# A new order for the first layer of a four-layer graph network: the weighted sum one group later, setup in the second step

## The diff under test

TensorE's step becomes: projection's high part, weighted sum (first half) of the group before, projection's low part, transposes of the next group, weighted sum (second half), scores, values of all four graphs, norms. The other engines' steps are put in the matching order; ScalarE normalises two groups ahead. The constants' setup on VectorE, with the two products that it needs of TensorE, moves into the step of group 1, and the weight splits on ScalarE and GpSimd behind it. After the loop the last group's weighted sum stands by itself.

```diff
@@ TensorE
-            def l0(g, first):
+            def l0(g, setup=None):
+                first = isinstance(g, int) and g == 0
                 pe.wait_ge(hi_ready, g + 1)
                 proj_t(0, m_hi, m_lo, "hi")
+                if not first:
+                    apply_rel(g - 1, 0)
                 pe.wait_ge(lo_ready, g + 1)
                 proj_t(0, m_hi, m_lo, "lo").then_inc(S("g_done"), 1)
-                if first:
-                    pe.wait_ge(su_dve, 2)
-                else:
-                    pe.wait_ge(S("fin0"), g)
-                v0(0)
+                turn(g + 1, 5)
+                if not first:
+                    apply_rel(g - 1, 1)
+                if setup:
+                    setup()
                 pe.wait_ge(S("gt_ready"), g + 1)
                 for b in range(GB):
...
                 m.then_inc(S("rel_done"), 1)
+                if first:
+                    pe.wait_ge(su_dve, 2)
+                else:
+                    pe.wait_ge(S("fin0"), g)
+                v0(0)
                 v0(1)
-                turn(g + 1, 5)
-                pe.wait_ge(S("rel_lo_ready"), g + 1)
-                pe.wait_ge(S("v_lo_ready"), 2 * g + 1)
-                apply_rel(0)
                 pe.wait_ge(S("rel2_ready"), g + 1)
...
                 m.then_inc(S("nrm_done"), 1)
-                pe.wait_ge(S("v_lo_ready"), 2 * g + 2)
-                apply_rel(1).then_inc(S("out0_done"), 1)
...
+            def turn_adj():
+                pe.wait_ge(S("nrm_ready"), 1)
+                pe.wait_ge(su_dve, 3)
+                pe.transpose(ps[:, 7, 0:N], adj_s[:], ident[:])
+                for c in range(C):
+                    m = pe.matmul(ps[:, 7, D:2 * D], bv_rep[:, c, :], w_o[:, c, :], start=(c == 0), stop=(c == C - 1))
+                m.then_inc(su_pe, 1)
+            l0(0)
+            l0(1, turn_adj)
+            with pe.Fori(2, G) as g:
+                l0(g)
+            apply_rel(G - 1, 0)
+            apply_rel(G - 1, 1)
@@ VectorE
+            def out0(g):
                 v_lo_part(g, 1)
...
                 dve.wait_ge(S("out0_done"), g + 1)
                 dve.wait_ge(S("rnrm_ready"), g + 1)
...
+            def l0(g, stats_args, between=None):
+                if not (isinstance(g, int) and g == 0):
+                    out0(g - 1)
+                if between:
+                    between()
+                dve.wait_ge(S("rel_done"), g + 1)
+                dve.tensor_tensor(rel[:].rearrange("p (b n) -> p b n", b=GB),
...
+                stats(g + 2, *stats_args)
+                dve.wait_ge(S("v_done"), 2 * g + 2)
+                hi_part(g + 1)
+                v_lo_part(g, 0)
+                dve.wait_ge(S("rel_hi_ready"), g + 1)
+                dve.tensor_tensor(rel_lo, rel[:], f32(rel_hi), ALU.subtract).then_inc(S("rel_lo_ready"), 1)
+                lo_part(g + 1)
+                dve.wait_ge(S("nrm_done"), g + 1)
+                dve.tensor_copy(nrm[:], ps[:, 7, 0:GB]).then_inc(S("nrm_ready"), 1)
...
+            l0(1, (3, x_in, 64), setup_adj)
@@ ScalarE
             def l0(g, nxt):
-                first = isinstance(g, int) and g == 0
-                if not first:
-                    normalise(g + 1, nxt)
                 act.wait_ge(S("g_done"), g + 1)
                 act.activation(buf_a[:], ps[:, 0:2, :], ACT.Copy).then_inc(S("gt_ready"), 1)
-                if first:
-                    normalise(g + 1, nxt)
-                v_hi_part(g, 0)
+                act.wait_ge(S("rel_done"), g + 1)
+                h_part(g + 1, 5)
                 act.wait_ge(S("rel_ready"), g + 1)
                 act.activation(rel_hi, rel[:], ACT.Copy).then_inc(S("rel_hi_ready"), 1)
+                act.activation(rel2[:], rel[:], ACT.Square).then_inc(S("rel2_ready"), 1)
+                v_hi_part(g, 0)
+                if nxt is not None:
+                    normalise(g + 2, nxt)
                 v_hi_part(g, 1)
-                act.activation(rel2[:], rel[:], ACT.Square).then_inc(S("rel2_ready"), 1)
-                h_part(g + 1, 5)
-
-            l0(0, 1)
+            normalise(1, 1)
+            l0(0, 2)
+            l0(1, 3)
             act.wait_ge(w_in2, 16 * len(loads2))
```

More of the change, by code:

```diff
@@ L306, in v0, with apply_rel @@
                 m.then_inc(S("v_done"), 1)
-            def apply_rel(half):
+            def apply_rel(g, half):
+                if half == 0:
+                    pe.wait_ge(S("rel_lo_ready"), g + 1)
+                pe.wait_ge(S("v_lo_ready"), 2 * g + half + 1)
                 for b in (2 * half, 2 * half + 1):
@@ L313, in apply_rel @@
                                       skip_group_check=True)
[L314 to L325, removed]
+                if half:
+                    m.then_inc(S("out0_done"), 1)
+            def turn_adj():
[11 more added lines that the diff above has]
+            apply_rel(G - 1, 1)
             def project_qk(bank, w_hi, w_lo, name):
@@ L593, in _ @@
             stats(1, 1, x_in, 32)
[L594 to L605, removed]
-            def setup_adj():
+            def setup_adj():
+                dve.wait_ge(w_in2, 16 * len(loads2))
+                dve.wait_ge(su_pool, 1)
+                dve.tensor_scalar(maskb[:], adj_n[:], -1.0, BIG, ALU.add, ALU.mult)
+                dve.tensor_scalar(beta_i[:], ident[:], beta_c[:, 0:1], None, ALU.mult)
+                mine(dve.tensor_scalar(b3_row[:], b3_row[:], -1.0, None, ALU.add))
+                dve.tensor_scalar(bqs_c[:], bq_c[:], float(HD) ** -0.5, None, ALU.mult)
+                for c in range(C):
+                    dve.tensor_scalar(bv_rep[:, c, :], ones[:], bv_c[:, c:c + 1], None, ALU.mult)
+                dve.wait_ge(S("dis_ready"), 1)
+                mine(dve.tensor_scalar(deg_pos[:], deg[:], 0.0, None, ALU.is_gt))
+                mine(dve.tensor_tensor(dis[:], deg_pow[:], deg_pos[:], ALU.mult))
+                dve.tensor_scalar(adj_s[:], adj_n[:], dis[:, 0:1], None, ALU.mult).then_inc(su_dve, 1)
                 dve.wait_ge(su_pe, 2)
@@ L618, in v_lo_part @@
                    .then_inc(S("v_lo_ready"), 1)
[L620 to L629, removed]
-                v_lo_part(g, 1)
[L631 to L636, removed]
+            def out0(g):
+                v_lo_part(g, 1)
                 dve.wait_ge(S("out0_done"), g + 1)
@@ L642, in l0 @@
                 i.then_inc(S("fin0"), 1)
-            l0(0, (2, x_in, 48), setup_adj)
-            with dve.Fori(1, G - 2) as g:
+            def l0(g, stats_args, between=None):
[5 more added lines that the diff above has]
+                dve.tensor_tensor(rel[:].rearrange("p (b n) -> p b n", b=GB),
+                                  ps[:, 4, :].rearrange("p (b n) -> p b n", b=GB),
+                                  bc(adj_n[:], GB), ALU.mult).then_inc(S("rel_ready"), 1)
+                stats(g + 2, *stats_args)
[7 more added lines that the diff above has]
+                dve.tensor_copy(nrm[:], ps[:, 7, 0:GB]).then_inc(S("nrm_ready"), 1)
+            l0(0, (2, x_in, 48))
+            l0(1, (3, x_in, 64), setup_adj)
+            with dve.Fori(2, G - 2) as g:
                 l0(g, (g + 2, x_in, g * 16 + 48))
@@ L648, in _ @@
             l0(G - 1, (1, S("fin0"), 2))
+            out0(G - 1)
             for c in range(C):
@@ L876, in _ @@
             act.activation(o1_hi[:], w_o[:], ACT.Copy).then_inc(su_hi, 1)
-            with act.Fori(1, G - 1) as g:
-                l0(g, g + 1)
-            l0(G - 1, 0)
+            with act.Fori(2, G - 2) as g:
+                l0(g, g + 2)
+            l0(G - 2, 0)
+            l0(G - 1, None)
             def take_turned(p, j):
@@ L1085, in _ @@
             l0(0)
+            l0(1)
             pool.wait_ge(su_hi, 1)
@@ L1089, in _ @@
             pool.tensor_tensor(o1_lo[:], w_o[:], f32(o1_hi[:]), ALU.subtract).then_inc(su_lo, 1)
-            with pool.Fori(1, G) as g:
+            with pool.Fori(2, G) as g:
                 l0(g)
```

## The computation

```python
def _L0_gnn_ref(neuron_states, adjacency, Wq, Wk, Wv):
    q = jnp.einsum('bnd,ed->bne', neuron_states, Wq)
    k = jnp.einsum('bnd,ed->bne', neuron_states, Wk)
    v = jnp.einsum('bnd,ed->bne', neuron_states, Wv)
    rel = jnp.einsum('bnd,bmd->bnm', q, k)
    rel = adjacency.T[None, :, :] * rel
    rel = rel / jnp.linalg.norm(rel, axis=2, keepdims=True)
    return jnp.einsum('bnm,bmd->bnd', rel, v)
...
h = jnp.maximum(_layernorm(x, axis=-1), 0.0)
x = x + _L0_gnn_ref(h, adj, L0_gnn_Wq, L0_gnn_Wk, L0_gnn_Wv)
```

## Baseline

| what | us |
|---|---|
| time, median of 3 runs (range) | 828.34 (828.24 to 829.95) |
| the profiled execution: time, span | 829.58, 827.8 |
| TensorE busy over the span | 739.7 (89%) |
| TensorE busy in the 20 us from 120 to 140 | 19.35 |
| TensorE waits on the residual add, 0 to 230 us | 8.7 in 14 waits, longest 0.7 |
| setup on VectorE ahead of the adjacency's transpose | 19.74 to 20.94 and 22.52 to 23.19 |
| first projection of the second layer starts | 208.61 |
| granted clock of the 20 us from 220 to 240, with an idle of 3.33 in it | 0.83 |

### One profiled run, no edit

The page is one execution under the profiler, slowest core; times in us unless marked ns, Lnnn a source line. Parts: engine busy times, 40 slices in busy tenths (PEclk is TensorE's granted clock), DMA queues, the critical chain, the costliest instruction groups (busy, mean ns, idle before and its releaser), DMA issues.

```text
span 827.8 us, 18850 instructions
## 1 busy us (share of the span) xinstructions
PE 739.7 (89%) x6545; PEld 637.1 (77%) x6545; DVE 654.3 (79%) x1293; ACT 530.8 (64%) x870; POOL 542.6 (66%) x496
## 2 busy tenths in 40 slices
PE   5999999999699999999999999999687778877997
PEld 4888888888577777778777777877576667666997
DVE  4666667767878889888888888888589999977884
ACT  2655544555476776767767776777577777755662
POOL 1632323232499999999999999999545555546983
PEclk9999999999999999999999999999999999999999
DMA  6441000000000000000000000000000000001333
GB/s 221 150 132 45 0 0 0 0 0 0 1 2 0 0 0 1 0 0 0 0 0 0 0 0 0 0 0 0 0 1 0 0 0 0 0 1 51 116 113 127
DMA packets 20913, 19.94 MB, mean 24 GB/s; under 512 B 1696, under 2 KB 20768, under 8 KB 20896
## 3 DMA queue, kind: packets, MB, share of 16 engines
q1 hardware_dynamic: 20896, 19.73, 7.3%
HBM read 11.34 MB, written 8.39 MB: 24 GB/s over the span
## 4 chain that ended last, share of the span: by engine, by line
POOL 34%; issue 28%; PE 15%; DVE 15%; ACT 5%; POOLq 1%; DMA 1%; DVEq 0%; SPq 0%; ACTq 0%
POOL pr L1106 11%; PE ps L241 7%; POOL pr L1099 7%; POOL rstd L1051 4%; POOL h_lo L1058 4%; POOL xs L1062 4%; DVE sums L675 2%; PE ps L510 2%; ACT pr L889 2%; DVE st L554 2%; DVE xs L753 2%; DVE h_lo L732 2%; PE ps L334 1%; PE ps L459 1%; DVE xs L759 1%
## 5 line engine op out<-in xcount | busy, mean ns | idle before, releaser
L1099 POOL TENSOR_TENSOR pr<-wstage,mx 128x1024 f32<-128x1024 f32 x64 | 121.5, 1898 | 22.8 <-DVE mx L670 20.3
L1106 POOL TENSOR_TENSOR pr<-pr,rinv 128x1024 f32<-128x1024 f32 x64 | 120.7, 1897 | 15.5 <-DVE rinv L680 15.5
L665 DVE TENSOR_TENSOR wstage<-ps,maskb 128x1024 f32<-128x1024 f32 x64 | 77.5, 1211 | 36.2 <-PE ps L350 36.2
L836 ACT ACTIVATE xn<-xs,nmr,rstd 128x256 f32 (+1 forms) x192 | 99.4, 592 | 7.5 <-POOL nmr L1054 7.5
L884 ACT ACTIVATE pr_t<-ps 128x512 f32<-128x512 f32 x128 | 72.7, 593 | 46.1 <-PE ps L363 46.1
L675 DVE TENSOR_REDUCE sums<-pr 128x8 f32<-128x1024 f32 x64 | 78.0, 1219 | 20.8 <-ACT pr L889 20.8
L554 DVE BATCH_NORM_STATS2 st<-xs 128x6 f32 (+1 forms) x256 | 89.4, 411 | 5.1 <-DMA xs<-in_x_dram 4.2
L889 ACT ACTIVATE pr<-pr 128x1024 f32<-128x1024 f32 x64 | 67.9, 1062 | 39.1 <-POOL pr L1099 39.0
L1046 POOL TENSOR_TENSOR veps<-mv,eps_c 128x4 f32<-128x4 f32 x64 | 25.5, 399 | 97.1 <-DVE mv L561 97.1
L363 PE MATMUL ps<-ident,pr 128*128 128x128 f32 x512 | 79.3, 289 | 8.3 <-POOL pr L1106 6.9
L670 DVE TENSOR_REDUCE mx<-wstage 128x8 f32<-128x1024 f32 x64 | 78.1, 1220 | 2.2
(11 more groups left out here) (154 smaller groups left out, 2071.1 us busy)
## 6 DMA issues: line engine op xcount, KB each, us to landing
xs<-in_x_dram SPq DMA_DIRECT2D x16, 512.0 KB, 3.6
out_dram<-xs SPq DMA_DIRECT2D x15, 512.0 KB, 3.0
out_dram<-xs SPq DMA_DIRECT2D x2, 256.0 KB, 2.2
wq<-in_L_gnn_Wq_dram SPq DMA_DIRECT2D x1, 256.0 KB, 3.6
wk<-in_L_gnn_Wk_dram SPq DMA_DIRECT2D x1, 256.0 KB, 4.3
wv<-in_L_gnn_Wv_dram SPq DMA_DIRECT2D x1, 256.0 KB, 4.0
w_o<-in_L_gnn_Wo_dram SPq DMA_DIRECT2D x1, 256.0 KB, 5.5
wstage<-in_L_gnn_Wq_dram SPq DMA_DIRECT2D x1, 256.0 KB, 5.7
```

The source lines that it names most:

```text
L665: dve.tensor_tensor(sc[:, b2], ps[:, 0:R, b2 * C * N:(b2 + 1) * C * N].rearrange("p r (f n) -> p r f n", f=C), maskb[:].unsqueeze(1).unsqu ...
L836: i = act.activation(xn[:, b, :], xg(g, b, 1), ACT.Identity, bias=nmr[:, 0, b:b + 1], scale=rstd[:, 0, b:b + 1])
L1099: pool.tensor_tensor(pr[:, half, b2].rearrange("p r f n -> p (r f) n"), sc[:, b2].rearrange("p r f n -> p (r f) n"), bcol(mx[:, b2, :], N) ...
L1106: pool.tensor_tensor(t, t, bcol(rinv[:, b2, :], N), ALU.mult).then_inc(S("prob_ready"), 1)
```

## A guess before measuring

TensorE was taken to set the pace. The loop's 8.8 us saving stood against 8.9 us of costs at both ends, plus 2.5 us for the clock: 830.8 us predicted, range 826.0 to 835.5.

## Measured

Change in run time: +0.58%.

The changed kernel takes 833.41 us (median of 6 runs, 832.03 to 835.0) against 828.29 us before (6 runs, 827.57 to 829.95): the ratio is 1.0058, with a 95% interval of 1.0044 to 1.0072. It is slower by 0.6%. Its profiled execution took 833.8 us, with a span of 832.0.

What follows compares the result with a forecast made beforehand.

Steps and rivals of the forecast that it cites:

- The loop: In 14 loop steps, the residual add runs beside the scores: about 11.1 us a step, 0.63 us saved, 8.8 us altogether.
- The setup's step: In group 1, TensorE waits for the add and VectorE's setup, then does its own products: some 5.3 us above a plain step.
- The weight splits: ScalarE's weight copies now delay group 2's scores: about 1.9 us.
- Group 1: In the opening, group 0 waits for the second group's normalisation; group 1 starts near 30.9 us instead of 31.75.
- the lump for the clock: Lower granted clock on TensorE put on two idle stretches of nearly 4 us: 2.5 us.
- The bare weighted sum: After the loop, the last weighted sum stands alone with two waits on VectorE: about 3.3 us.
- The way to the other side: Ties cost nothing, clock holds: step 10.9 us, loop gives 11.6 against 8.9, about 825.6 us; chance of faster 0.23.
- the ties: Three near ties left in a loop step (activations' high part, low part, the add): 0.1 us each or less to 0.2.
- the 3.7 us for groups 0 and 1: In the opening, group 1's longer step with its earlier start leaves group 2 about 3.7 us later than before.

## Looking back

### Why the prediction was right

The forecast was 830.8 us, slower by about 2.5 us; the kernel took 833.41 us against 828.29, slower by 5.1 us, inside the range of 826.0 to 835.5. The direction and the places of the gain and of the costs were right; the size was half of what came, in a range 9.5 us wide.

The main cause: moving the setup into group 1's step puts VectorE's setup between TensorE's weighted sum and its scores. VectorE first adds the weighted sum to x (1.66 us) and then does the setup; TensorE idles 3.54 us for the two, makes its two products of the setup (1.28 us, from 40.92 to 42.20), then runs the scores at half the clock (3.31 us instead of 1.95), and the step takes 17.34 us instead of 11.76. These 5.6 us are more than the whole loss of the layer (197.32 - 193.08 = 4.24 us). With VectorE's setup alone put back ahead of group 0, where VectorE idles, the step took 11.96 us and the kernel 830.34 us; with the weight splits put back as well it took 827.53 us, 0.9988 of the kernel before (0.9977 to 0.9999). By these medians the setup's place is worth 3.1 us and, once it is back, the splits' place another 2.8. So the new order does not lose time; the moves that came with it do. Without them it gains 0.8 us: the opening and the bare weighted sum at the end still take back most of what the loop gives.

- The loop was said to come to 11.1 us a step, 0.63 us saved, since the add runs beside the scores. It took 11.09 us (122.03 / 11) against 11.73. Right.
- The setup's step was said to cost 5.3 us above a plain step: the add, the setup and TensorE's products. It cost 17.34 - 11.09 = 6.25 us, 1.36 of them the slow scores, which the prediction had put down to the clock. Right, with 4.9 us for the rest.
- The weight splits were said to cost 1.9 us, on ScalarE alone. The steps of groups 2 and 3 are 2.22 and 1.44 us above the loop's. This is the term that was sized wrong: the wait for ScalarE came as said (1.80 us), but GpSimd's share, five subtractions from 55.63 to 61.87 us, was priced at nothing, and it holds up group 4's normalisation, for which TensorE waits 0.82 us.
- Group 1 was said to start 0.85 us sooner than before, with group 0 waiting for the second group's normalisation. Counted from the first projection it starts 1.05 us later. The wait was seen; that the transposes and scores behind it would take 1.97 and 3.56 us at a granted clock of 0.50 was only in the lump for the clock.
- That lump was 2.5 us for two idle stretches, an estimate from one 20 us stretch of the kernel before with a granted clock of 0.83. It measured 3.9 us: with the idle filled by matmuls the transposes took 1.03 us and both score blocks 1.95 us. It was put on top of the time before, though, and the kernel before also ran 6.6 us of its opening at a granted clock of 0.53 to 0.54, an estimated 3.1 us lost; against it the clock cost only some 0.8 us more, or 1.1 with the products in group 1 counted, the second of which took 1.36 us where it took 1.03 with the setup back. The prediction left this out.
- The bare weighted sum was said to cost 3.3 us. The end is 14.84 us, 3.75 above a step of the loop, where it was 12.56 before, 0.83 above its step: 2.9 us. In the executions with the setup back and with the idle filled it was 15.4 us, which makes 3.5. Right.
- The way to the other side named in the prediction, ties that cost nothing and a clock that holds, did not come: the ties cost the 0.2 us that were counted, and the clock fell twice.

Together: 2.6 us were summed up (8.9 + 2.5 - 8.8; in the 8.9, the 3.7 us for groups 0 and 1 should read 3.8, 5.3 less 0.85 and 0.63). The layer lost 4.24 us: the splits were 1.8 and the clock 1.4 us dearer than said, and the end 0.4, the setup without its slow scores 0.4 (5.3 against 4.9) and group 0 without its slow blocks 0.6 us (1.05 - 2.55 against -0.85) cheaper, with 0.2 us more from the loop. That the sum came no further off is in part luck, since misses of both signs cancel in it. The two profiled executions differ by 4.2 us (833.8 and 829.58), as the layers do; the remaining 0.9 us to the medians' 5.1 no run here ties to the change.

### What to carry to other kernels

When a loop is reordered to remove a wait, price the first and last steps in the same way: eleven steps saved 7.05 us here, and one setup block placed between two matmul stages took back 5.6. Put one-off work where its own engine idles and nobody waits for its result (here VectorE, idle for 9.35 us in group 0), and check which other engine would run beside it: with the weight splits alone put back, GpSimd ran beside VectorE's setup, TensorE waited 8.12 us for it instead of 3.54, and the kernel took 835.29 us. An idle stretch of TensorE is to be charged with the slow matmuls behind it as well: here 3.9 us in the trace for two waits of 5.24 and 3.54 us, and 2.2 us in the time when the waits were filled. Look first for the slow stretches that the kernel has already, here an estimated 3.1 us, since only the difference is a loss.

### What the runs showed of the hardware that was not expected

VectorE's short setup operations take 0.22 to 0.28 us each in the changed kernel. When the weight splits alone were put back behind group 0's step, GpSimd subtracted weights beside them in pieces of 1.25 to 1.30 us, and they took 0.66 to 1.36 us: about one operation got through for each of GpSimd's. Behind GpSimd's last piece, which ended at 44.40 us, VectorE's next operations took 0.14 to 0.29 us again. The Trainium skill, "SBUF — State Buffer", section "SBUF: two separate sides", says that VectorE and GpSimd share one pair of ports as an exclusive lock, which the one that starts first holds for a whole instruction; on VectorE's side this concerns operations in a two-port mode, or with two SBUF inputs against a GpSimd operation that reads SBUF. This trace agrees with it (1.30 us against 0.28); in which mode the setup operations ran, no run here shows.

The same shows in small, where VectorE's operation is a subtraction with two SBUF inputs. The power of the norms on GpSimd took 1.98 us in the kernel before, beside VectorE's subtraction of 1.23 us, and takes 1.01 us in the new order, behind it:

```profile
113.48 1.23 DVE L570 TENSOR_TENSOR h_lo<-h_t,h_hi 128x1024 fp32r<-128x1024 f32 x1
113.59 1.98 POOL L1083 TENSOR_TENSOR rnrm<-nrm,expo 128x4 f32<-128x4 f32 x1 [4.30 <-DVE nrm L633]
```

```profile
131.56 1.22 DVE L582 TENSOR_TENSOR h_lo<-h_t,h_hi 128x1024 fp32r<-128x1024 f32 x1
132.93 1.01 POOL L1103 TENSOR_TENSOR rnrm<-nrm,expo 128x4 f32<-128x4 f32 x1 [2.06 <-DVE nrm L658]
```

The slow clock does not follow one idle time alone: behind a wait of 1.80 us group 2's scores took 2.05 us in the changed kernel, and behind one of 1.81 us they took 3.15 us with VectorE's setup alone put back (granted clock 0.62 there, 1.00 in the changed kernel). Nor do the same instructions always get the same clock: behind the same wait of 1.93 us the first projection ran at a granted clock of 1.00 in the changed kernel (14 to 18 us), and at 0.50 from 17 to 20 us with the weight splits alone put back. What decides between the two was not tried.
